# A second stage in chunks of 336 entries instead of tiles of 128

## The edit

The entries of an expert are taken in chunks of 336, in three parts of 128, 128 and 80 rows. All three parts are gathered and turned ahead; the first layer has a block of W1 stationary and the 336 turned rows moving, so that it gives h with its 512 features along partitions, four blocks of 128. GELU reads it from PSUM with b1 as a bias for each partition, and the turning of h and its copy fall away. The second layer is done for each part, with the part's columns of h stationary and W2 moving in 512 columns as before. The output rows of a chunk have three buffers, and the adds of a chunk are three indirect DMAs. Buffers, tables and semaphores follow; b1 is turned once.

```diff
-TILES_MAX = (2 * N + E * (P - 1)) // P
+
+C = 336
+PARTS = tuple((s * P, min(P, C - s * P)) for s in range((C + P - 1) // P))
+SP = len(PARTS)
+CHUNKS_MAX = (2 * N + E * (C - 1)) // C
+CHUNKS_OF_ONE = (N + C - 1) // C
...
+        hT = hplace[:, 0:FB * C].bitcast(F16).rearrange("p (a f n) -> p a f n", a=2, f=FB)
+        hgelu = hplace[:, FB * C:FB * C + 2 * C].rearrange("p (a n) -> p a n", a=2)
         xln = sb("xln", [P, D], F32)
         ysum = xln[:]
         xln2 = sb("xln2", [P, D], F32)
-        wsum = xln2[:]
+        yout = (xb[:, 0], xb[:, 1], xln2[:])
         xTs = sb("xTs", [P, 3, 2, KB, P], F16)
         xT = xTs[:, 0:2]
         x2T = xTs[:, 2]
         code1h = xTs[:, 1:3].rearrange("p a b c d -> p (a b c d)").rearrange("p (r w c n) -> p r w c n", r=2, w=BANKW, c=GRP)
-        xsT = x2T
...
             def gather(i):
+
 
                 pool.wait_ge(S["ents_in"], 16 * (i + 1))
                 if not (isinstance(i, int) and i == 0):
-                    pool.wait_ge(S["xs_done"], i)
-                    pool.wait_ge(S["xs_in"], 16 * i)
-                pool.tensor_copy(gidx[:], ents[:, bass.ds(i & 7, 1), 0:1].rearrange("p a n -> p (a n)")
-                                 ).then_inc(S["gidx_done"], 1)
+                    pool.wait_ge(S["xs_done"], SP * i)
+                    pool.sem_inc(S["pool_passed"], 1)
+                pool.tensor_copy(gidx[:], entry_column(i, 0)).then_inc(S["gidx_done"], 1)
                 pool.wait_ge(S["gidx_done"], i + 1)
                 pool.sem_inc(S["pool_passed"], 1)
-                pool.indirect_dma_start(xs, None, rows, bass.IndirectOffsetOnAxis(ap=gidx[:, 0:1], axis=0)
-                                        ).then_inc(S["xs_in"], 16)
+                for p, (_, n) in enumerate(PARTS):
+                    pool.indirect_dma_start(xs[0:n, p, :], None, rows, bass.IndirectOffsetOnAxis(ap=gidx[0:n, p:p + 1], axis=0)
+                                            ).then_inc(xs_in[p], 16)
 
             for h in range(2):
                 pool.wait_ge(row_out[h], 16 * (TILES // 2))
             gather(0)
             gather(1)
-            gather(2)
             pool.wait_ge(S["table_done"], 1)
-            last = pool.value_load(last_tile[0:1, E - 1:E], min_val=E - 1, max_val=TILES_MAX - 1)
+            second_last = pool.value_load(last_two[0:1, 0:1], min_val=E - 2, max_val=CHUNKS_MAX - 2)
...
+            def take_dest(i):
+
+
...
+                pool.tensor_copy(dest_i[:], entry_column(i, 1)).then_inc(S["dest_done"], 1)
...
+                for p in range(1, SP):
+                    pool.tensor_scalar(pad_shift[:, p:p + 1], dest_i[:, p:p + 1], float(N), float(P * p), ALU.is_ge, ALU.mult
+                                       ).then_inc(S["dest_done"], 1)
...
+            def add_rows(i, p):
+
+                n = PARTS[p][1]
+                pool.wait_ge(S["y_done"], SP * i + p + 1)
+                pool.sem_inc(S["pool_passed"], 1)
+                pool.indirect_dma_start(acc, bass.IndirectOffsetOnAxis(ap=dest_i[0:n, p:p + 1], axis=0), yout[p][0:n], None,
+                                        compute_op=ALU.add).then_inc(y_added[p], 16)
+
+            def add_chunk(i, ahead):
+
+                take_dest(i)
+                for p in range(SP - 1):
+                    add_rows(i, p)
+                if ahead:
+                    gather(i + 2)
+                add_rows(i, SP - 1)
+
+            with pool.Fori(0, second_last) as i:
+                add_chunk(i, True)
+            add_chunk(second_last, False)
+            add_chunk(last, False)
 
...
-            def gelu(i):
...
+            def gelu(i, e, f):
+                act.wait_ge(S["l1_done"], FB * i + f + 1)
+                act.wait_ge(S["hlo_done"], FB * i + (f - 1 if f >= 2 else 0))
+                act.activation(hgelu[:, f % 2, :], psH[:, f], ACT.Gelu, scale=1.0 / SCALE,
+                               bias=b1T[:, bass.ds(FB * e + f, 1)]).then_inc(S["gelu_done"], 1)
+                act.wait_ge(S["gelu_done"], FB * i + f + 1)
+                act.copy(hT[:, 0, f, :], hgelu[:, f % 2, :]).then_inc(S["hhi_done"], 1)
+
+            def high_rows(i, p):
+                first, n = PARTS[p]
+                place = psX[p] if isinstance(i, int) and i == 0 else psT[:]
+                act.wait_ge(S["xs_done"], SP * i + p + 1)
+                act.copy(xsT[:, 0, :, first:first + n], place[:, :, 0:n]).then_inc(S["rows_hi"], 1)
+
+            def gated(i, p):
+                n = PARTS[p][1]
+                act.wait_ge(ysum_done[p], i + 1)
                 if not (isinstance(i, int) and i == 0):
-                    act.wait_ge(S["l1_done"], i)
-                act.copy(xsT[:, 0], psT[:]).then_inc(S["rows_hi"], 1)
-
-            def gated(i):
-                act.wait_ge(S["ysum_done"], i + 1)
-                if not (isinstance(i, int) and i == 0):
-                    act.wait_ge(S["y_added"], 16 * i)
-                act.activation(yout, ysum, ACT.Copy,
-                               scale=ents[:, bass.ds(i & 7, 1), 2:3].rearrange("p a n -> p (a n)").bitcast(F32)
+                    act.wait_ge(y_added[p], 16 * i)
+                act.activation(yout[p][0:n], ysum[0:n], ACT.Copy,
...
+            def chunk(i, e, first_chunk, final):
+
+                high_units(e, first_chunk, range(0, 3))
+                gelu(i, e, 0)
+                gelu(i, e, 1)
+                high_units(e, first_chunk, range(3, 5))
+                gelu(i, e, 2)
+                gelu(i, e, 3)
+                if not final:
+                    high_rows(i + 1, 0)
+                high_units(e, first_chunk, range(5, 6))
+                if not final:
+                    high_rows(i + 1, 1)
+                gated(i, 0)
+                high_units(e, first_chunk, range(6, 8))
+                if not final:
+                    high_rows(i + 1, 2)
+                gated(i, 1)
+                if not final:
+                    load_entries(i + 3)
+                gated(i, 2)
+
+            for p in range(SP):
+                high_rows(0, p)
             with act.Fori(0, last) as i:
-                e, _, first_tile = experts_of(act, i)
-                gelu(i + 1)
-                high_rows(i + 2)
...
-            def copy_rows(i):
-                dve.wait_ge(S["rows_hi"], i + 1)
...
-            def sum_h(i, e):
...
+            def low_rows(i, p):
+                first, n = PARTS[p]
+                place = psX[p] if isinstance(i, int) and i == 0 else psT[:]
+                dve.wait_ge(S["rows_hi"], SP * i + p + 1)
+                dve.tensor_tensor(xsT[:, 1, :, first:first + n], place[:, :, 0:n], xsT[:, 0, :, first:first + n], ALU.subtract
+                                  ).then_inc(S["xsT_copied"], 1)
+
+            def split_h(i, f):
+
+                dve.wait_ge(S["hhi_done"], FB * i + f + 1)
+                dve.tensor_tensor(hT[:, 1, f, :], hgelu[:, f % 2, :], hT[:, 0, f, :], ALU.subtract).then_inc(S["hlo_done"], 1)
+
+            def sum_y(i, e, p):
+
+                n = PARTS[p][1]
+                dve.wait_ge(S["l2_done"], SP * i + p + 1)
+                dve.wait_ge(S["ffn_bias_in"], 16 * e + 16)
+                if not (isinstance(i, int) and i == 0 and p == 0):
+                    dve.wait_ge(S["y_done"], SP * i + p)
+                bias2 = ffn_bias[0:n, bass.ds(e & 3, 1), :].rearrange("p a n -> p (a n)")
+                dve.scalar_tensor_tensor(ysum[0:n], psY[p][0:n].rearrange("p a n -> p (a n)"), 1.0 / SCALE, bias2,
+                                         ALU.mult, ALU.add).then_inc(ysum_done[p], 1)
+
...
+            def chunk(i, e, first_chunk, final):
+
+                low_units(e, first_chunk, range(0, 3))
+                split_h(i, 0)
+                split_h(i, 1)
+                low_units(e, first_chunk, range(3, 5))
+                split_h(i, 2)
+                split_h(i, 3)
+                if not final:
+                    low_rows(i + 1, 0)
+                low_units(e, first_chunk, range(5, 6))
+                sum_y(i, e, 0)
+                if not final:
+                    low_rows(i + 1, 1)
+                low_units(e, first_chunk, range(6, 8))
+                sum_y(i, e, 1)
+                if not final:
+                    low_rows(i + 1, 2)
+                sum_y(i, e, 2)
+
+            for p in range(SP):
+                low_rows(0, p)
             with dve.Fori(0, last) as i:
-                e0, e1, first_tile = experts_of(dve, i)
...
-
-            def turn_rows(i):
-                pe.wait_ge(S["xs_in"], 16 * (i + 1))
-                if not (isinstance(i, int) and i == 0):
-                    pe.wait_ge(S["xsT_copied"], i)
-                turn(xs, S["xs_done"])
+            pe.wait_ge(S["b1_in"], 16)
+            pe.wait_ge(S["x1_done"], TILES)
+            pe.transpose(psA[:, 1, 0:E * FB], b1rows[:], ident32[0:E * FB, 0:E * FB]).then_inc(S["b1_turned"], 1)
+
+            def turn_rows(i, p):
+                n = PARTS[p][1]
```

(220 more changed lines are left out.)

76 lines of the change are left out of this document (22 added, 54 removed).

## The computation

```python
edge_index = jnp.stack([src, dst])
x = x + _L0_gnn_ref(_layernorm(x), edge_weight, L0_gnn_bias, edge_index)       # W of 1024 x 1024 from 21250 edges; x @ W.T + bias
x = x + _L0_ffn_ref(_layernorm(x)[None], router_w, w1, b1, w2, b2)[0]
...
def _L0_ffn_ref(hidden_states, router_w, w1, b1, w2, b2):
    x = hidden_states                                                          # 1250 rows of 1024
    router_logits = jnp.einsum('bth,eh->bte', x, router_w)                     # 8 experts
    topk_values, topk_indices = jax.lax.top_k(router_logits, 2)
    topk_weights = jax.nn.softmax(topk_values, axis=-1)
    h1 = jnp.einsum('bth,efh->btef', x, w1) + b1                               # w1: 8 x 512 x 1024
    h1 = jax.nn.gelu(h1, approximate=False)
    expert_outputs = jnp.einsum('btef,ehf->bteh', h1, w2) + b2                 # w2: 8 x 1024 x 512
    gather_idx = topk_indices[..., None]
    topk_expert_outputs = jnp.take_along_axis(expert_outputs, gather_idx, axis=2)
    return jnp.sum(topk_expert_outputs * topk_weights[..., None], axis=2)
```

## The kernel as it stood

| what | value |
|---|---|
| median of three runs | 569.91 us |
| profiled execution, its own time | 569.59 us |
| its span in the profile | 567.8 us |
| TensorE matmuls (PE) busy | 459.6 us, 81% |
| TensorE weight loads (PEld) busy | 244.4 us, 43% |
| VectorE (DVE) busy | 349.7 us, 62% |
| ScalarE (ACT) busy | 249.1 us, 44% |
| GpSimd (POOL) busy | 185.9 us, 33% |
| first layer, line 1348, 576 matmuls | 132.1 us busy |
| second layer, line 1371, 576 matmuls | 128.2 us busy |
| memory traffic | 75.12 MB read, 28.42 MB written |

### One profiled run, no edit

The page is one execution under the profiler, slowest core; times in us unless marked ns, Lnnn a source line. Parts: engine busy times, 40 slices in busy tenths (PEclk is TensorE's granted clock), DMA queues, the critical chain, the costliest instruction groups (busy, mean ns, idle before and its releaser), DMA issues.

```text
span 567.8 us, 11066 instructions
## 1 busy us (share of the span) xinstructions
PE 459.6 (81%) x2629; PEld 244.4 (43%) x2630; DVE 349.7 (62%) x676; ACT 249.1 (44%) x390; POOL 185.9 (33%) x407
## 2 busy tenths in 40 slices
PE   1167777999999992069999999999999999999820
PEld 0144453454555551034545454554544545555400
DVE  4979995578888765416648467384673855744300
ACT  0669993344444422025436255272562725522300
POOL 5584000546665554211222233222332222422220
PEclk9998999999999996577999999999999999999975
DMA  5203424799999963155767869779596793454676
GB/s 163 38 17 103 110 73 109 229 311 295 281 270 224 272 168 111 38 186 190 227 158 235 264 157 307 177 215 291 131 318 153 215 316 87 80 125 91 150 152 207
DMA packets 41182, 102.83 MB, mean 181 GB/s; under 512 B 8988, under 2 KB 17934, under 8 KB 40974
## 3 DMA queue, kind: packets, MB, share of 16 engines
q1 hardware_dynamic: 27406, 69.71, 38.3%
q0 software_dynamic: 9280, 31.50, 25.0%
q10 hardware_dynamic: 4464, 1.24, 1.0%
HBM read 75.12 MB, written 28.42 MB: 182 GB/s over the span
## 4 chain that ended last, share of the span: by engine, by line
PE 27%; DMA 17%; issue 5%; ACT 3%; DVE 3%; POOL 2%; POOLq 1%; ACTq 1%; DVEq 0%
DMA arena<-rows,gidx 15%; PE psA L1371 13%; PE psW L1348 10%; PE psT L1184 4%; ACT xb L686 1%; DMA acc<-xb,dest_i 1%; DVE xln L1126 1%; ACT arena L695 1%; POOL gidx L494 1%; PE psW L1358 1%; ACTq L277 0%; DVE xTs L1109 0%; DMA lists<-ent,slot_i 0%; DMA ents<-lists 0%; ACT xTs L680 0%
## 5 line engine op out<-in xcount | busy, mean ns | idle before, releaser
L1348 PE MATMUL psW<-arena,xTs 128*128 (+1 forms) x576 | 132.1, 387 | 3.3 <-DVE xTs L1109 3.2
L1371 PE MATMUL psA<-arena,xTs 128*128 (+1 forms) x576 | 128.2, 379 | 1.7 <-DVE xTs L1136 1.7
L1348 PEld LDWEIGHTS psW<-arena,xTs 128*128 128x128 f16 x576 | 56.3, 99 | 69.2 <-issue 6.4
L1371 PEld LDWEIGHTS psA<-arena,xTs 128*128 128x128 f16 x576 | 56.3, 98 | 64.5 <-DVE xTs L1136 1.9
L519 POOL DMA_INDIRECT acc<-xb,dest_i x24 | 41.6, 1732 | 80.0 <-ACT xb L686 80.0
L1149 DVE SCALAR_TENSOR_TENSOR arena<-staging,arena 128x1024 f32 x56 | 65.4, 1219 | 2.1 <-issue 1.2
L686 ACT ACTIVATE xb<-xln,ents 128x1024 f32<-128x1024 f32 x24 | 27.5, 1146 | 88.0 <-DMA ents<-lists 40.4
L695 ACT ACTIVATE arena<-staging 128x1024 f32 (+1 forms) x56 | 54.5, 1046 | 23.2 <-DMA ents<-lists 23.2
L1225 PE MATMUL psA<-arena,xTs 128*128 128x512 f16 x240 | 55.2, 379 | 1.8 <-DMA arena<-staging 1.8
L1225 PE MATMUL psW<-arena,xTs 128*128 128x512 f16 x240 | 54.5, 379 | 2.4 <-issue 2.4
L1126 DVE SCALAR_TENSOR_TENSOR xln<-psA,arena 128x1024 f32<-128x1024 f32 x24 | 29.3, 1222 | 39.6 <-PE psA L1371 39.6
(11 more groups left out here) (158 smaller groups left out, 594.0 us busy)
## 6 DMA issues: line engine op xcount, KB each, us to landing
staging<-w1u SPq DMA_DIRECT2D x32, 512.0 KB, 5.4
staging<-w2u SPq DMA_DIRECT2D x32, 512.0 KB, 5.9
xb<-bias SPq DMA_DIRECT2D x10, 512.0 KB, 9.1
xb<-x POOLq DMA_DIRECT2D x10, 512.0 KB, 8.5
acc<-arena SPq DMA_DIRECT2D x10, 512.0 KB, 8.6
rows<-staging SPq DMA_DIRECT2D x10, 512.0 KB, 3.9
out<-acc SPq DMA_DIRECT2D x9, 512.0 KB, 4.9
xin<-x SPq DMA_DIRECT2D x8, 512.0 KB, 5.7
```

What stands on the lines that cost most here:

```text
L1348: ins = pe.matmul(psH, xsT[:, part, k, :], slot[:, wpart, k // 2, cols], start=(k == 0 and part == 0 and wpart == 0), stop=(k == KB - 1 an ...
L1371: ins = pe.matmul(psA[:, b, :], hT[:, part, f, :], slot[:, wpart, 4 + f, b * HALF:(b + 1) * HALF], start=(f == 0 and part == 0 and wpart = ...
```

## Timing with the edit

The edit saved 5.4% of the run time.

The changed kernel takes 539.71 us in the median (538.63 to 540.26, 4 runs) where the kernel before took 570.12 us (569.39 to 570.90, 4 runs): a ratio of 0.9464, 95% interval 0.9444 to 0.9484. The profiled execution of it took 540.26 us, with a span of 538.4 us (567.8 us before).

What follows compares the result with a forecast made beforehand. It took TensorE's matmul work to bound the second stage: 34 us less (290 to 256), minus 3 to 4 us at the start and 2 to 4 us of weight waits, net about 27 us less; 543 us, 532 to 562 in 8 of 10.

Steps and rivals of the forecast that it cites:

- Eight chunks, one for each expert: Second stage: 2,500 entries over eight experts average 312, so one chunk per expert was assumed, eight in all.
- A first-layer matmul costs its moving columns, 142 ns, 13.6 us a chunk; weight loads stay hidden: First layer: 96 matmuls of 336 columns per chunk, 142 ns each, 13.6 us; 99 ns weight loads run beside them.
- The second layer keeps its time, 80 rows costing what 128 do: Second layer: each chunk keeps 72 matmuls of 512 columns, 15.5 us.
- The old tile is 12.07 us of TensorE work, and TensorE, busy 160.2 of 164 us, is the limit: Old second stage: 5.18 + 5.20 + 1.06 + 0.63 us per tile, 290 us for 24 tiles, with TensorE the limit.
- The term forecast at 34 us: TensorE's second stage: 24 old tiles at 290 us become eight chunks of 32 us, 256 us, so 34 us less.
- The first products wait 3 to 4 us longer for three parts, and start slowly: Start of second stage: waiting for three gathered and turned parts instead of one gives back 3 to 4 us.
- Weights arriving in a shorter time cost 2 to 4 us of waits: Middle of second stage, DMA busy 0.78: weights arriving for a shorter expert's time add 2 to 4 us of waits.
- The end after the last matmul stays at 25 us: Kernel's end: sums, adds and output copies after the last matmul were left at 25 us, unchanged.

## Afterwards

### Why the prediction was right in its sum, and where it was wrong

The main cause: the second stage of TensorE went from 296.6 to 251.6 us, because its work fell by 29.6 us (first layer of 336 instead of 3 x 128 columns -14.9, no turning of h -10.8, fewer columns in turning rows -3.9) and because waits, slow first matmuls and other filling between the matmuls nearly went away (17.2 us before, 1.8 after: -15.4). In its second stage the new kernel follows TensorE's work: with chunks of 384 it took 556.3 us instead of 539.7, and with 9.45 us of turns put back into TensorE's stream, as many for a chunk as turning h took for three tiles before, it took 549.2 us. In the kernel before, leaving out 9 us of such turns was worth only 1.9 us, since its tiles were held by rounds: a gather could start only when its one buffer had been turned, and the weighted rows of a tile could be written only when the add from their one buffer had landed. At the end of the kernel 11.6 us were lost again, some 8 of them to the pace at which SyncE issues the output copies.

Point by point:

- **Eight chunks, one for each expert.** Right: the trace has 768 first-layer matmuls, 8 x 96.
- **A first-layer matmul costs its moving columns, 142 ns, 13.6 us a chunk; weight loads stay hidden.** Right: 13.68 us (13.68/96 = 142.5 ns) at a granted clock of 1.00, and 15.60 us (162.5 ns) with 384 columns. The Trainium skill, page "TensorE: Matmul & The Clock Gate", section "Back-to-back issue gap", gives columns / 2.4 + 2.5 ns as the gap of an isolated matmul at the full clock, an estimate of 142.5 ns for 336 columns and 162.5 ns for 384. The same section has a stream of weight loads and matmuls go faster than that at many columns, 131 ns for 512; here the measurement decides, as the streams took the isolated figure, at 512 columns too (5.18/24 = 215.8 ns).
- **The second layer keeps its time, 80 rows costing what 128 do.** Right: 5.18 us for each of the three parts.
- **The old tile is 12.07 us of TensorE work, and TensorE, busy 160.2 of 164 us, is the limit.** This step failed. The work of an old tile is 11.68 us (5.18 + 5.18 + 0.87 + 0.45); the sum took 1.06 and 0.63 us for the two turns from busy times, which contain the ends of pipelined matmuls (and so put the new turns at 2.8 us a chunk, which took 2.30). The waits were left out, so that 290 us stood for the old stage and not 296.6. And the busy share hid the rounds: leaving out 9 us of that work gave 1.9 us, with the number of tiles in the same 164 us unchanged at 13.6, and gathers cut to 16 rows gave 5.0 us without any less TensorE work. The share itself was about right: 13.6 tiles of 11.68 us are 159 of the 164 us. What it does not tell is what less work is worth. The Trainium skill says in "Perfetto Trace Analysis", section "Identifying the Most-Contended Engine", that matmul busy share is not a good measure of how close a kernel is to its roofline, because pipelined instructions look smaller in the trace; here the share of 98% was not too small, and the reason why it misled is another, the rounds. The term forecast at 34 us (290 - 256) measured 45.0 (296.6 - 251.6).
- **The first products wait 3 to 4 us longer for three parts, and start slowly.** Right: 4.0 us later, and the first chunk's first layer took 15.37 instead of 13.68 us, at a granted clock of 0.95 from 250 to 283 us where the later chunks have 1.00.
- **Weights arriving in a shorter time cost 2 to 4 us of waits.** Wrong: this term is 0, as DMA is busy 0.79 in the middle and TensorE waits for nothing there.
- **The end after the last matmul stays at 25 us.** This step failed as well: 36.6 us. The last three parts follow each other in 5.2 us, where the last tiles followed in 7.4 to 11.7 us, and the first copy now leaves with the last matmul instead of 9 us ahead of it. When all rows were ready the copies still left only every 3.5 us, as SyncE loads three values and waits three times for each where it loaded one and waited once. With the three values packed into one word and the three waits kept, the pace was 2.4 us, the end 28.2 us, and the kernel took 531.9 us.

So the forecast was 34 - 3.5 - 3 = 27.5 us, called about 27, and the trace gives 45.0 - 4.0 - 11.6 = 29.4 us. The stage gained 14 us more than forecast (11 of it in the work and the old waits, 3 in the weights), the end lost 11.6 us that were put at nothing. That the sum came out right is luck: the two misses nearly cancelled.

Still open: of the 15.4 us of waits and filling, the 5.0 us of the gather were shown by a run; the rest (the hand-over between the layers at both ends, the slow first matmuls, the add's round) is read from the traces and was not tried one by one. Of the 11.6 us lost at the end, the run with one packed word accounts for some 8; the other 3 were not taken apart.

### What to carry to other kernels

A high busy share of an engine does not price its work: look in the chain for a round that comes back once per tile through a single buffer, and take a little of the engine's work away to see whether the time follows. A larger unit of work can do more than cut work: here it passed such rounds less often and had a buffer for each part, and TensorE's waits in the middle were gone; which of the two did it was not tried. Before leaving an end "as it is", look at what the issuing queue does for each transfer, as value loads and waits add up when everything becomes ready at once.

### What the runs showed of the hardware

A copy on SyncE's queue that first loads three values, waits for three semaphores and then issues 512 KB left every 3.5 us, with one value load, a few bit operations and three waits every 2.4 us, with one load and one wait (the kernel before) every 1.8 to 2.0 us; its own issue took only 0.6 us of that. DMA, busy 0.79 in the middle of the new kernel, cost TensorE no wait at all: the gathers for a chunk are issued from 315.75 us on and land in 4.3 to 7.4 us, and TensorE turns the first of these rows at 328.60 us.
